# Reordering dt, conv and z work between a token stem and a state space layer

**Trace summary.** The page is one execution under the profiler, slowest core; times in us unless marked ns, Lnnn a source line. Parts: engine busy times, 40 slices in busy tenths (PEclk is TensorE's granted clock), DMA queues, the critical chain, the costliest instruction groups (busy, mean ns, idle before and its releaser), DMA issues.

```text
span 132.3 us, 2467 instructions
## 1 busy us (share of the span) xinstructions
PE 120.2 (91%) x894; PEld 95.6 (72%) x894; DVE 67.5 (51%) x231; ACT 54.0 (41%) x134; POOL 39.9 (30%) x66
## 2 busy tenths in 40 slices
PE   5989999999999839998888999999999999999940
PEld 2224548968887635797766746999999999999930
DVE  1299980725999752477973385665513133031130
ACT  4144435602614996483721287000635414531400
POOL 7200000222491260001132003775375633533050
PEclk9999999999999965899999999999999999999995
DMA  3999999999999999991002100267462221100010
GB/s 44 379 400 395 306 320 265 245 319 297 306 305 302 317 311 306 297 292 37 0 0 71 53 0 0 69 122 130 117 127 50 61 30 36 38 14 0 4 33 19
DMA packets 13287, 21.23 MB, mean 160 GB/s; under 512 B 1752, under 2 KB 9290, under 8 KB 13274
## 3 DMA queue, kind: packets, MB, share of 16 engines
q1 hardware_dynamic: 11978, 18.95, 47.7%
q0 software_dynamic: 1152, 1.93, 8.1%
q10 hardware_dynamic: 144, 0.17, 1.0%
HBM read 19.51 MB, written 1.97 MB: 162 GB/s over the span
## 4 chain that ended last, share of the span: by engine, by line
PE 68%; DVE 13%; ACT 8%; DMA 4%; issue 2%; POOL 1%; SPq 1%; POOLq 0%; DVEq 0%
PE ps L1411 12%; PE ps L1150 9%; PE ps L1398 8%; PE ps L1381 6%; PE ps L1104 5%; PE ps L1402 5%; DVE arena L836 5%; PE ps L1362 4%; DMA arena<-wtok_dram 4%; PE ps L1267 3%; PE ps L1370 2%; PE ps L1317 2%; PE ps L1310 2%; PE ps L1357 1%; DVE arena L760 1%
## 5 line engine op out<-in xcount | busy, mean ns | idle before, releaser
L693 ACT ACTIVATE arena<-ps,b 128x128 f32<-128x128 f32 x48 | 13.3, 375 | 27.9 <-PE ps L1402 27.9
L450 POOL TENSOR_TENSOR rstd<-var,minus_half 128x2 f32<-128x2 f32 x8 | 5.5, 698 | 47.5 <-DVE var L782 24.8
L1411 PE MATMUL ps<-w,arena 128*128 128x192 f32 x96 | 17.0, 328 | 0.0
L1073 DVE SCALAR_TENSOR_TENSOR arena<-ps,arena 128x192 f32<-128x192 f32 x8 | 3.3, 417 | 25.3 <-PE ps L1411 21.0
L1411 PEld LDWEIGHTS ps<-w,arena 128*128 128x128 f32 x96 | 15.4, 190 | 0.2
L1150 PEld LDWEIGHTS ps<-arena 128*128 128x128 f32 (+1 forms) x64 | 10.2, 189 | 6.7 <-DVE arena L760 4.9
L1150 PE MATMUL ps<-arena 128*128 128x193 f32 (+1 forms) x64 | 13.5, 343 | 0.7 <-DVE arena L760 0.6
L760 DVE SCALAR_TENSOR_TENSOR arena<-arena,vec 128x192 f32<-128x192 f32 (+1 forms) x31 | 12.4, 417 | 1.6 <-ACT arena L563 0.7
L510 POOL DMA_INDIRECT out<-arena,tok_w x8 | 8.0, 1005 | 16.2 <-DVE arena L1073 16.2
L1398 PE MATMUL ps<-xr,w1a 128*128 128x128 f32 x96 | 12.0, 275 | 0.0
L495 POOL DMA_INDIRECT arena<-expert_rows,tok_u x8 | 7.9, 982 | 13.2 <-DVE tok_u L1000 11.1
(11 more groups left out here) (185 smaller groups left out, 193.0 us busy)
## 6 DMA issues: line engine op xcount, KB each, us to landing
w<-w_dram SPq DMA_DIRECT2D x9, 576.0 KB, 12.3
w1a<-w1a_dram SPq DMA_DIRECT2D x9, 384.0 KB, 11.2
arena<-wtok_dram SPq DMA_DIRECT2D x7, 480.0 KB, 7.2
w1b<-w1b_dram SPq DMA_DIRECT2D x18, 96.0 KB, 11.5
arena<-xT_dram SPq DMA_DIRECT2D x6, 256.0 KB, 8.9
win<-win_dram SPq DMA_DIRECT2D x1, 676.5 KB, 13.0
token_base<-h SPq DMA_DIRECT2D x4, 96.5 KB, 3.2
expert_rows<-u SPq DMA_DIRECT2D x1, 384.0 KB, 2.7
```

What stands on the lines that cost most here:

```text
L693: last = act.activation(hT[:, j % 2, f * P:(f + 1) * P], ps[:, l1_bank(j, f), l1_cols(f)], ACT.Gelu, bias=bias[:, f:f + 1])
L1411: last = mm(ps[:, 4 + j % 2, 0:D], hT[:, j % 2, f * P:(f + 1) * P], w2[:, expert(j), f], start=(f == 0), stop=(f == FC - 1))
```

**Starting point.**

| what | value |
|---|---|
| time, median of 3 runs (lowest, highest) | 132.7 us (132.61, 134.29) |
| the profiled execution: its own time | 134.22 us |
| span of the profiled execution, first to last instruction | 132.3 us |
| TensorE busy, share of the span | 120.2 us, 91% |
| VectorE busy | 67.5 us, 51% |
| ScalarE busy | 54.0 us, 41% |
| GpSimd busy | 39.9 us, 30% |
| mean granted clock of TensorE | 0.963 of full speed |
| chain of work that ended last, by engine | PE 68%, DVE 13%, ACT 8%, DMA 4%, issue 2% |

**Computes.**

```python
h = _L0_tok_ref(x, gamma, beta, W, b)          # shifted images -> 512 tokens x 192
h = h + _L0_attn_ref(_layernorm(h), ...)       # below
h = h + _L0_ffn_ref(_layernorm(h), ...)        # 9 experts, one picked for each token

# _L0_tok_ref: 3840 features of a token (16*16*3 pixels in 5 shifts)
normed = (x - mu) * rsqrt(var + 1e-5) * gamma + beta
return einsum('bnd,de->bne', normed, W) + b

# _L0_attn_ref(u, ...): DI = 384, 64 states, 6 heads of 64, chunk = 64 = the tokens of an image
zxbcdt = u @ W_in.T
z, xBC = zxbcdt[..., :384], zxbcdt[..., 384:896]
dt = softplus(zxbcdt[..., 896:] + dt_bias)
xBC = silu(causal_conv_4_taps(xBC) + conv_b)
x, Bm, Cm = xBC[..., :384], xBC[..., 384:448], xBC[..., 448:]
# one chunk an image, so that only the diagonal term is left:
# Y[l] = sum over s <= l of (C[l] . B[s]) * exp(sum of A*dt over (s, l]) * dt[s] * x[s]
y = (Y + x * D_param) * silu(z)
y = y * rsqrt(mean(y * y) + 1e-5) * norm_w
return y @ W_out.T
```

**Change tried.** Six things are moved or reshaped; the arithmetic is the same.

- In the stem, the gamma sums and the sums of squares of half A for chunks 4 and 5 stand each behind the projection of the next chunk, and the sum of the squares over all features (`token_squares(0)`) stands before the wait for the gamma rows, in another bank; ScalarE copies the beta rows last.
- The second half of the turned tokens of half B goes to bank 7 in place of bank 6, and is turned behind the first z block of half A; the third z block of half A moves behind all xBC blocks of half B.
- dt is projected before the first xBC block of half B, and turned behind that block; VectorE adds its bias before `conv(3, 0)`, and computes `dt` and `adt` before `conv(1, 1)`.
- ScalarE runs the softplus behind the first last tap of half B, then fetches the Silu table behind the second.
- The products of C and B are two 64x64 blocks for each tile (16 records of TensorE for 4 tiles) in place of one 128x128 product, of which two 64x64 blocks were used; one VectorE operation masks all.
- TensorE waits for six finished convolution blocks, not eight, before the decay sums.

```diff
@@ -59,7 +59,7 @@
 
 WARM = 3
 TB = (1, 2, 5, 6)
-LN1 = ((1, 2), (5, 6))
+LN1 = ((1, 2), (5, 7))
 LAST = 96
 RANKS = 2 * P
 COUNTS = RANKS + TILES * NR
@@ -585,11 +584,11 @@
                 if t + 1 < KT:
                     first_shift(t + 1)
                 square_pixels(t, 0)
-            act.wait_ge(beta_rows_ready, 1)
-            act.activation(beta_rows[:], ps[:, 7, 0:2 * D], ACT.Copy).then_inc(beta_rows_copied, 1)
             keep_square_rows(0)
             act.wait_ge(gamma_rows_ready, 1)
             act.activation(part[:, 0:D], ps[:, 4, 0:D], ACT.Copy).then_inc(gamma_rows_copied, 1)
+            act.wait_ge(beta_rows_ready, 1)
+            act.activation(beta_rows[:], ps[:, 7, 0:2 * D], ACT.Copy).then_inc(beta_rows_copied, 1)
             act.wait_ge(gamma_sums_ready, 1)
             act.activation(csc[:, 0:D], ps[:, 4, D:2 * D], ACT.Copy).then_inc(csc_ready, 1)
             for t in range(KT):
@@ -626,15 +625,15 @@
             for n in range(NC4):
                 last_tap(n, 0)
             keep_turned(1)
-            last_tap(0, 1)
             act.wait_ge(dt_projected, 1)
             act.activation(part[:, 0:P], ps[:, 4, 0:P], ACT.Copy).then_inc(dt_copied, 1)
-            last_tap(1, 1)
-
+            last_tap(0, 1)
             act.wait_ge(dt_biased, 1)
             link(act.activation(dta[:], dtx[:], ACT.Abs))
             link(act.activation(dta[:], dta[:], ACT.Exp, scale=-1.0))
             act.activation(dta[:], dta[:], ACT.Ln, bias=1.0).then_inc(softplus_ready, 1)
+            last_tap(1, 1)
+            fetch_table(ACT.Silu)
             last_tap(2, 1)
             last_tap(3, 1)
             for n in range(NC4):
@@ -776,7 +775,7 @@
 
                 r = PAIR[half]
                 dve.wait_ge(token_squares_ready, half + 1)
-                link(dve.scalar_tensor_tensor(var[:, r], ps[:, 4, 2 * D + 2 * half:2 * D + 2 * half + 2], 1.0 / FEATS,
+                link(dve.scalar_tensor_tensor(var[:, r], ps[:, 3 + half, 2 * half:2 * half + 2], 1.0 / FEATS,
                                               square[:, r], ALU.mult, ALU.subtract))
                 dve.wait_ge(eps_set, 1)
                 dve.scalar_tensor_tensor(var[:, r], var[:, r], EPS, eps[:].to_broadcast([P, 2]),
@@ -844,29 +843,26 @@
             conv(1, 0)
             keep_turned(1)
             conv(2, 0)
-            conv(3, 0)
-            conv(0, 1)
 
             dve.wait_ge(dt_turned, 1)
             dtb = vec[:, V_DTB:V_DTB + NH].unsqueeze(1).to_broadcast([P, TILES, NH])
             dt_rows = ps[:, 4, P:2 * P].rearrange("p (t n) -> p t n", n=QW)[:, :, 0:NH]
             dve.tensor_tensor(dtx[:], dt_rows, dtb, ALU.add).then_inc(dt_biased, 1)
-            conv(1, 1)
+            conv(3, 0)
+            conv(0, 1)
             dve.wait_ge(softplus_ready, 1)
             dve.wait_ge(a_ready, 1)
             link(dve.scalar_tensor_tensor(dt[:], dtx[:], 0.0, dta[:], ALU.max, ALU.add))
             eab = ea[:].unsqueeze(1).to_broadcast([P, TILES, NH])
             dve.scalar_tensor_tensor(adt[:], dt[:], -1.0, eab, ALU.mult, ALU.mult).then_inc(adt_ready, 1)
+            conv(1, 1)
             conv(2, 1)
             conv(3, 1)
 
             dve.wait_ge(cb_ready, 1)
-            for b in range(P // SEQ):
-                r = slice(b * SEQ, (b + 1) * SEQ)
-                cumb = cum[r].unsqueeze(1).to_broadcast([SEQ, TILES, SEQ])
-                dve.tensor_tensor(GTm[r], ps[r, 3].rearrange("p (t l) -> p t l", l=P)[:, :, r], cumb,
-                                  ALU.mult).then_inc(cb_masked, 1)
-            dve.wait_ge(cb_masked, 2)
+            cumb = cum.unsqueeze(1).to_broadcast([P, TILES, SEQ])
+            link(dve.tensor_tensor(GTm[:], ps[:, 3, 0:TILES * SEQ].rearrange("p (t l) -> p t l", l=SEQ), cumb,
+                                   ALU.mult))
 
             def mix(i):
 
@@ -1138,7 +1134,7 @@
             def token_squares(half):
                 pe.wait_ge(square_rows_copied, half + 1)
                 for i in (2 * half, 2 * half + 1):
-                    last = mm(ps[:, 4, 2 * D + i:2 * D + i + 1], square_rows[:, i * P:(i + 1) * P], mean[:, 0:1],
+                    last = mm(ps[:, 3 + i // 2, i:i + 1], square_rows[:, i * P:(i + 1) * P], mean[:, 0:1],
                               start=True, stop=True)
                 last.then_inc(token_squares_ready, 1)
 
@@ -1170,15 +1166,18 @@
                 if t == QUADS:
                     gamma_sums(range(QUADS))
                     square_sums(range(QUADS), 0)
+                if t > QUADS:
+                    gamma_sums((t - 1,))
+                    square_sums((t - 1,), 0)
             beta_sums((KT - 1,)).then_inc(beta_rows_ready, 1)
-            square_sums(range(QUADS, KT), 0).then_inc(square_rows_ready, 1)
-            gamma_sums(range(QUADS, KT)).then_inc(gamma_rows_ready, 1)
+            gamma_sums((KT - 2,))
+            square_sums((KT - 2, KT - 1), 0).then_inc(square_rows_ready, 1)
+            gamma_sums((KT - 1,)).then_inc(gamma_rows_ready, 1)
             project(KT - 1, (0, 1)).then_inc(projected, 1)
+            token_squares(0)
             pe.wait_ge(gamma_rows_copied, 1)
             mm(ps[:, 4, D:2 * D], mean[:], part[:, 0:D], start=True, stop=True).then_inc(gamma_sums_ready, 1)
             project(0, (2, 3))
-            pe.wait_ge(csc_ready, 1)
-            token_squares(0)
             pe.wait_ge(beta_rows_copied, 1)
             mm(ps[:, 7, 0:D], ones[0:1], vec[0:1, V_TOKB:V_TOKB + D], start=True, stop=False)
             pe.wait_ge(pick_ready, 3 * QUADS)
@@ -1226,7 +1225,7 @@
 
             pe.wait_ge(consts_loaded, 16)
             turn(0, u_ready, ln1_parts, LN1[0], u_turned)
-            pe.wait_ge(var_ready, 1)
+            pe.wait_ge(csc_ready, 1)
             token_squares(1)
             pe.wait_ge(b1_loaded, 16)
             for f in range(FC):
@@ -1240,22 +1239,22 @@
                 project_xbc(n, 0)
             pe.wait_ge(h_ready, TILES)
             project_z(0, 0)
+            turn(1, u_ready, ln1_parts, LN1[1], u_turned, TOKENS // 2)
             project_z(1, 0)
-            turn(1, u_ready, ln1_parts, LN1[1], u_turned, TOKENS // 2)
-            project_z(2, 0)
             pe.wait_ge(uT_ready[1], 2)
-            project_xbc(0, 1)
-            project_xbc(1, 1)
             for k in range(2):
                 for i in range(TILES):
                     last = mm(ps[i * QW:(i + 1) * QW, 4, 0:P], win[:, k, DI:DI + QW],
                               uT[0:DH, k, i * P:(i + 1) * P], start=(k == 0), stop=(k == 1),
                               skip_group_check=True, tile_position=(0, i * QW))
             last.then_inc(dt_projected, 1)
-            project_xbc(2, 1)
+            project_xbc(0, 1)
             pe.wait_ge(dt_copied, 1)
             pe.transpose(ps[:, 4, P:2 * P], part[:, 0:P], ident).then_inc(dt_turned, 1)
+            project_xbc(1, 1)
+            project_xbc(2, 1)
             project_xbc(3, 1)
+            project_z(2, 0)
             for c in range(DC):
                 project_z(c, 1)
 
@@ -1313,10 +1312,12 @@
 
             pe.wait_ge(conv_silu_ready, 2)
             for i in range(TILES):
-                r = slice(i * P, (i + 1) * P)
-                last = mm(ps[:, 3, r], acc[0:DS, 3, r], Ct[0:DS, r], start=True, stop=True)
+                for b in range(2):
+                    t = slice(i * P + b * SEQ, i * P + (b + 1) * SEQ)
+                    last = mm(ps[b * SEQ:(b + 1) * SEQ, 3, i * SEQ:(i + 1) * SEQ], acc[0:DS, 3, t], Ct[0:DS, t],
+                              start=True, stop=True, skip_group_check=True, tile_position=(0, b * SEQ))
             last.then_inc(cb_ready, 1)
-            pe.wait_ge(conv_ready, 2 * NC4)
+            pe.wait_ge(conv_ready, NC4 + 2)
             pe.wait_ge(dt_biased, 1)
             segments(0)
             segments(1)
@@ -1328,7 +1329,6 @@
             turn_x(2)
             turn_x(3)
             pe.wait_ge(skip_ready, DC)
-            pe.wait_ge(cb_masked, 2)
             pe.wait_ge(decay_ready, 3)
             skip_term(0)
             ssd(0)
```

More of the change, by code:

```diff
@@ L284, in vit_tower @@
         cb_ready = sem("cb_ready")
-        cb_masked = sem("cb_masked")
         x_turned = sem("x_turned")
```

**Predicted.** TensorE was taken to bound the chain up to about 31 us, ScalarE's list 40 to 60 us. Gains of 0.2 and 3.8 us made 4.0, less about 0.6: 3.4 us, so 129.3 us, range 128.3 to 131.2.

**Effect.** The edit saved 1.8% of the run time.

The kernel after takes 131.07 us (median of 10 runs, 130.85 to 131.25). The kernel before took 134.27 us in the same comparison (10 runs, 132.53 to 134.71); the ratio is 0.9815, 95% interval 0.977 to 0.9859, so that it is faster is clear, and whether by over 2% is not. From the 132.7 us that the forecast started from, the gain is 1.63 us. The profiled executions took 134.22 and 131.06 us, with spans of 132.3 and 129.2 us.

What follows compares the result with a forecast made beforehand.

Steps and rivals of the forecast that it cites:

- the base: Whole kernel: the 3.4 us gain was taken off 132.7 us, the median of three runs, giving 129.3 us.
- the 0.6 us deducted for a clock that might still fall: TensorE near 50 us: remaining pauses may cost it clock for part of the stretch, about 0.6 us off the gain.
- the stem: Up to about 31 us, TensorE almost without a gap: moved token sums only change its order, 0.2 us gained.
- The gate: After one table load and three z Silus: gate at 55.5 us, not 59.31, so 3.8 us off the path.
- The last decay Exp: ScalarE, after the decay sums: at full clock it comes at about 52.0 us, 55.83 before.
- the first one: First decay Exp on ScalarE: starts at about 50.1 us, not 52.09, its table load still in front.
- The early table fetch: ScalarE, half B: Silu table (1.28 us) fetched while the third and fourth xBC blocks wait for bank space.
- The products of C and B: TensorE, after Silu of C and B: the C products shrink from 2.07 us to about 0.4.
- the way to 133.9 us by a half clock up to 58 us: TensorE at half clock from 50 to 58 us: skip terms and state space products double, some 5 us against 3.8 won.

**Why the forecast of 129.3 us was wrong.**

**The main cause of the gain is TensorE's clock.** Before, TensorE idled 2.63 us while ScalarE loaded the Silu table and computed Silu of C and B; in that gap its granted clock fell from 1.00 to 0.50 (2.4 to 1.2 GHz) and stayed there until about 54 us. With three dummy matmuls in that gap and nothing else changed, the kernel before took 131.75 us in place of the 134.22 us of its profiled execution, with the clock at 1.00: 2.5 us. VectorE's multiply with Silu(z), the gate behind the state space product, started at 56.65 us in place of 59.31, and at 56.65 us too in an execution without the filler whose clock didn't fall (a kernel that has only the 64x64 products of the change). The whole change gave 3.2 us between the profiled executions (134.22 to 131.06). Against the kernel before's quicker executions (about 132.8 us), which had lost less clock, the same filler gave about 1.0 us and the whole change about 1.7. "TensorE: Matmul & The Clock Gate" of the Trainium skill says in its part on the clock gate that "the default state is throttled, and activity releases the throttle"; by that rule, the trace agrees: 1.00 became 0.50 in an idle stretch and came back under load. It wasn't certain, though: with the same 2.63 us idle, the clock stayed at 1.00 in the execution with the 64x64 products alone.

**The rest is an account of three parts, by differences of medians.** From 131.75 us (before, at full clock) the new order of dt, z, taps and waits, with the stem's column sums still in groups of four, went to 130.49 us: 1.26 us won (130.49 also has the early Silu fetch and the earlier `token_squares(0)`). Spreading the sums then lost 0.58 us, to 131.07. The 64x64 products gave nothing at full clock: with 128x128 products the kernel after took 131.01 us. On the kernel before they went with a median of 132.40 us and, in most executions, less lost clock; that they are the reason isn't shown.

**The step that failed: the base.** The forecast took 3.4 us, worked out from a profile, off the median of three runs, 132.7 us. Those three were 132.61, 132.70 and 134.29 us, and the execution whose trace was read, half clock and all, took 134.22. From 132.7 us the kernel after is 1.63 us faster, less than half of the 3.4. The gain in the profiled executions was 3.16 us, near the 3.4 forecast; from 134.22 us the same 3.4 would have given 130.8. Of the miss of 1.77 us (131.07 less 129.3) the base makes 1.52 (134.22 less 132.7), and the size of the gain 0.24. That 0.24 is so small is partly luck: the 0.6 us deducted for a clock that might still fall wasn't needed, and it made up for most of the 0.8 us by which the stem was wrong (0.2 won was forecast, 0.58 was lost). The measured 131.07 us lies 0.13 us inside the top of the forecast's range. In the executions of 132.5 to 133.1 us the clock had been lost in part only (mean 0.973 to 0.978 against 0.963 to 0.966), so there was about 1.5 us less to win (134.22 less 132.7).

**The gate: 3.8 us forecast, 3.2 measured** (59.31 to 56.11 us). The last decay Exp, ScalarE's exponential of the decay sums, was expected at 52.0 us and started at 52.63, the first one at 50.1 and started at 50.43. The forecast put the first one's 2.0 us down to the new order on ScalarE, which was to set the pace. The filler alone brought 1.11 us of it (52.09 to 50.98), with the old order. The stem accounts for 0.33 us or more of the 0.61 by which the gate came later than the 55.5 us expected: VectorE's first tap of the convolution starts at 34.92 us, against 34.59 in the profile that the forecast read and 34.20 to 34.30 in three more with the old stem.

**The stem: 0.2 us of gain forecast, 0.58 us of loss measured.** The forecast had read that TensorE runs almost without a gap there, and still gave the moved sums a gain. It took the sums to cost the same wherever they stand. Before, sums of four chunks in a row, which write four different quarters of the output, overlapped; spread between projections, the two sums of one chunk go to the same quarter. In the chain of waits a stretch with one chunk's beta sums took 0.74 us, and with two more sums 1.20, so 0.23 us for each; eight sums in a group beside as many beta sums took 1.50 less 0.74, so 0.10 us for each (0.76 over 8). The other six moved sums took 1.56 less 0.74, so 0.14 us for each, with the two sums of a chunk side by side as well. That regrouping brings 0.58 us back is measured; that the quarters are the reason is read from these rows and not tried by itself.

**The early table fetch: taken as hiding 1.28 us, a loss of up to 0.25 us.** The forecast had the load stand where ScalarE waited for xBC blocks. There was hardly such a wait: the third block was ready and the fetch pushed its last tap back to 44.97 us. Without the fetch Silu of C starts at 45.67 us in place of 45.87, with 0.10 us of that already won before the edit acts, and the kernel takes 130.82 us.

**The products of C and B: expected to shrink from 2.07 to 0.4 us and counted in; they shrank to 0.68 and don't count.** Their end was not what the first decay Exp waited for once the clock was at 1.00; its own table load ended later. What sets that load is when ScalarE finishes its last Silu of xBC, at 49.12 us in the kernel after and 50.05 before. Now that Silu waits 0.17 us for VectorE, whose convolution ends at 48.45 us; before, VectorE was done at 48.24 us and ScalarE's own list was the later.

**The deduction of 0.6 us for pauses near 50 us, and the way to 133.9 us by a half clock up to 58 us, didn't come.** In the kernel after, TensorE was busy 2.98 us of the 4 at 50 to 54 us, with one wait of 1.02 us, and was granted 1.00 there.

**What to carry to other kernels.**

Before subtracting a gain read in a profile, put the profiled execution's own time beside the runs: where times fall into groups, find which group the rows belong to and compare the mean clocks. Where the clock falls behind an idle stretch, fill it with matmuls into a free bank first; it takes two lines, and it gave 2.5 us here against the profiled execution, where the whole change gave 3.2, and 1.0 against the quicker ones. Try small matmuls that write different column quarters as one group (0.58 us here), and don't fetch a function table in front of work that is ready.

**What the runs showed of the hardware.**

- The same 2.63 us without a matmul was followed by half clock in two profiled executions (134.22 and 134.21 us) and not in a third, of a kernel that differs only behind the gap (131.61 us). In timed executions the mean clock took three levels, 0.963 to 0.966, 0.973 to 0.978, and 0.985 or more, and the times followed them: with the 64x64 products alone 134.40, 132.26 to 132.59, and 131.53 to 131.93 us. One kernel thus has up to three groups of times by the clock, on one core. The half clock of both profiles lasted about 6.8 us and began in the gap, 1.6 and 2.2 us behind the last matmul.
- At 0.50 the four 128x128 products took 2.07 us, at 1.00 they took 1.16; the sums of two tiles (128x384) took 2.93 and 1.56 us.
- A table load took 1.28 us in every place. "ScalarE activation tables: per-element evaluation and per-set limits" of the Trainium skill gives 1283 ns for a change of table set; the traces agree.
- Eight 64x64 products in two blocks of rows took 0.68 us where four 128x128 ones took 1.16, and the one mask operation of VectorE 0.41 us where two on half the partitions took 0.88.
